# Final residual sums of a transformer layer: every third token tile on VectorE instead of GpSimd

### What does this kernel compute?

```python
x = x + _layernorm(_L0_attn_ref(_layernorm(x), w_qkv, w_out))
x = x + _layernorm(_L0_ffn_ref(_layernorm(x), ...))   # (z - mean) / sqrt(var + 1e-5), over 1024
```

### What does the change do?

For tiles 2, 5, 8, 11 and 14, ScalarE adds the shift to the residual `x1b` in place of norming `zin`, and VectorE makes `zin * rstd + x1b` in one pass. VectorE issues that pass two tiles behind its statistics, after the shift of the tile between (for tile 14: after the shift of tile 15). GpSimd adds the other 11 tiles. The sync queue waits on one semaphore for each of the two engines, and stores in the order of the tiles as before.

```diff
@@ sp_moe
-            e.wait_ge(out_ok, tt + 1)
+            if tt % 3 < 2:
+                e.wait_ge(out_ok[0], tt - tt // 3 + 1)
+            else:
+                e.wait_ge(out_ok[1], tt // 3 + 1)
@@ pool_moe
-            e.wait_ge(x1_in[tt // 4], 64)
-            e.wait_ge(zn_ok, tt + 1)
-            e.tensor_tensor(x1b[tt][:, :], x1b[tt][:, :], zin[tt][:, :], OP.add).then_inc(out_ok, 1)
+            if tt % 3 < 2:
+                e.wait_ge(x1_in[tt // 4], 64)
+                e.wait_ge(zn_ok, tt + 1)
+                e.tensor_tensor(x1b[tt][:, :], x1b[tt][:, :], zin[tt][:, :], OP.add).then_inc(out_ok[0], 1)
@@ act_norm
-        e.activation(zin[tt][:, :], zin[tt][:, :], AF.Identity, scale=frr[:, tt:tt + 1],
-                     bias=fmr[:, tt:tt + 1]).then_inc(zn_ok, 1)
+        if tt % 3 < 2:
+            e.activation(zin[tt][:, :], zin[tt][:, :], AF.Identity, scale=frr[:, tt:tt + 1],
+                         bias=fmr[:, tt:tt + 1]).then_inc(zn_ok, 1)
+        else:
+            e.wait_ge(x1_in[tt // 4], 64)
+            e.activation(x1b[tt][:, :], x1b[tt][:, :], AF.Identity, scale=1.0, bias=fmr[:, tt:tt + 1]).then_inc(zn_ok, 1)
@@ dve_moe
             if tt >= 1:
                 dve_mean(e, tt - 1)
+            if tt >= 2 and (tt - 2) % 3 == 2:
+                dve_out(e, tt - 2)
         dve_mean(e, NT - 1)
+        dve_out(e, NT - 2)
+
+    def dve_out(e, tt):
+        e.wait_ge(zn_ok, tt + 1)
+        e.scalar_tensor_tensor(x1b[tt][:, :], zin[tt][:, :], frr[:, tt:tt + 1], x1b[tt][:, :], OP.mult, OP.add).then_inc(out_ok[1], 1)
```

More of the change, by code:

```diff
@@ L1047, in build_nc @@
     x1_in, z_in = [sem(f"x1{i}_in") for i in range(C)], [sem(f"z{i}_in") for i in range(NT)]
-    zv_ok, zi_ok, zm_ok, zn_ok, out_ok, out_st = sem("zv_ok"), sem("zi_ok"), sem("zm_ok"), sem("zn_ok"), sem("out_ok"), sem("out_st")
+    zv_ok, zi_ok, zm_ok, zn_ok, out_ok, out_st = sem("zv_ok"), sem("zi_ok"), sem("zm_ok"), sem("zn_ok"), [sem("outp_ok"), sem("outv_ok")], sem("out_st")
     def b8(t, n=NT):
```

### What did one profiled run look like?

The page is one execution under the profiler, slowest core; times in us unless marked ns, Lnnn a source line. Parts: engine busy times, 40 slices in busy tenths (PEclk is TensorE's granted clock), DMA queues, the critical chain, the costliest instruction groups (busy, mean ns, idle before and its releaser), DMA issues.

```text
span 1937.0 us, 29220 instructions; the slowest of 8 cores (1898.3 to 1937.0 us)
## 1 busy us (share of the span) xinstructions
PE 1554.0 (80%) x8168; PEld 764.6 (39%) x8168; DVE 1197.5 (62%) x2066; ACT 742.6 (38%) x1383; POOL 608.9 (31%) x493
## 2 busy tenths in 40 slices
PE   3777868777788887763999899789879899999950
PEld 1333334334344443442444444344434344444420
DVE  5455666655666667456666576566646566767537
ACT  1244555445456665750223233222222223323215
POOL 3000000000000001001465465455525465656417
PEclk9888998888889998865999999999989899999875
DMA  9999999999999997581556853988898794562177
GB/s 182 140 125 120 127 133 137 132 138 144 143 135 137 137 137 153 215 196 65 109 83 193 183 83 79 301 211 218 216 229 243 197 317 93 125 221 37 23 242 306
DMA packets 98392, 310.21 MB, mean 160 GB/s; under 512 B 40704, under 2 KB 46848, under 8 KB 90304
## 3 DMA queue, kind: packets, MB, share of 16 engines
q0 software_dynamic: 78352, 244.73, 68.4%
q1 hardware_dynamic: 19888, 63.62, 9.8%
HBM read 951.88 MB, written 116.92 MB: 552 GB/s over the span
## 4 chain that ended last, share of the span: by engine, by line
PE 30%; DMA 13%; POOL 4%; issue 3%; DVE 2%; DVEq 1%; ACT 1%; POOLq 0%; ACTq 0%; SPq 0%
PE psU L1210 19%; PE psY L1231 9%; DMA wupa<-wub,dni 9%; DMA wdn<-wdb,dni 4%; POOL wdn L1087 1%; PE psV L1220 1%; POOL x1b L1153 1%; POOL wupc L1087 1%; PE psV L1190 1%; POOL xtm L1091 1%; POOL b1bc L1087 1%; DVEq L1494 0%; DMA zt<-ysb,sidx 0%; PE psY L1167 0%; DVEq L1378 0%
## 5 line engine op out<-in xcount | busy, mean ns | idle before, releaser
L530 DVE TENSOR_REDUCE mxv<-psS 128x1 f32<-128x512 f32 (+1 forms) x448 | 252.3, 574 | 192.5 <-PE psS L888 96.2
L1210 PE MATMUL psU<-wupa,xfm 128*128 128x512 bf16 x1248 | 293.9, 390 | 59.8 <-DMA wupa<-wub,dni 58.3
L1246 ACT ACTIVATE gt<-gt 128x512 f32<-128x512 f32 x156 | 98.2, 630 | 595.1 <-DVE gt L1467 595.1
L731 ACT ACTIVATE attnT<-psTT 128x512 bf16<-128x512 f32 x448 | 223.0, 506 | 224.5 <-PE psTT L914 105.2
L1231 PE MATMUL psY<-wdn,hf 128*128 128x512 bf16 x1248 | 299.4, 383 | 7.7 <-DMA wdn<-wdb,dni 5.5
L1210 PE MATMUL psU<-wupc,xfm 128*128 128x512 bf16 x1248 | 286.6, 383 | 0.0
L1467 DVE TENSOR_TENSOR gt<-psU,b1bc 128x512 f32<-128x512 f32 x156 | 107.8, 691 | 257.1 <-PE psU L1210 255.2
L819 PE MATMUL psPP<-t1fm,wqk 128*128 128x512 bf16 x512 | 204.7, 423 | 32.5 <-DVE kaug L523 22.0
L453 POOL TENSOR_SCALAR xre<-xre,ost 128x1024 f32<-128x1024 f32 x12 | 34.1, 2843 | 599.6 <-ACT ost L772 599.6
L1511 DVE COPY wupc<-wupc 128x8192 bf16 x76 | 174.6, 2297 | 64.9 <-DMA wupc<-wuc,sti 38.1
L911 PE MATMUL psTT<-qaug,kaug 128*128 128x512 bf16 x448 | 161.5, 361 | 65.4 <-ACT attnT L731 34.0
(11 more groups left out here) (281 smaller groups left out, 2095.6 us busy)
## 6 DMA issues: line engine op xcount, KB each, us to landing
wub<-wua POOLq DMA_DIRECT2D x8, 4096.0 KB, 383.3
wdb<-wdn POOLq DMA_DIRECT2D x8, 4096.0 KB, 425.6
xln<-x SPq DMA_DIRECT2D x18, 512.0 KB, 13.7
zt<-xln SPq DMA_DIRECT2D x16, 512.0 KB, 13.3
x1b<-x SPq DMA_DIRECT2D x16, 512.0 KB, 11.2
zin<-zt SPq DMA_DIRECT2D x16, 512.0 KB, 12.1
y<-x1b SPq DMA_DIRECT2D x16, 512.0 KB, 2.7
xre<-x SPq DMA_DIRECT2D x14, 512.0 KB, 20.2
```

What stands on the lines that cost most here:

```text
L530: e.tensor_reduce(mxv[:, m:m + 1], psS[:, b0:b0 + w], AX.X, OP.max).then_inc(mx_ok, 1)
L731: e.activation(attnT[:, (u % NA) * W + qs:(u % NA + 1) * W], psT[u % 2][:, qs:512], AF.Exp).then_inc(p_ok, 1)
L1210: mm = e.matmul(psU[n % 2][:, g * 512:(g + 1) * 512], xfm[b % 2][:, kc * B:(kc + 1) * B], w[:, w0 + kc * 1024 + g * 512:w0 + kc * 1024 + ( ...
```

### How fast was the old version?

| | us |
|---|---|
| median of 3 runs | 1936.7 (1934.24 to 1936.83) |
| the profiled execution | 1938.53 |
| its span, slowest core (5) | 1937.0 |
| spans of the cores | 1898.3 to 1937.0 |
| PE busy | 1554.0 (80%) |
| DVE busy | 1197.5 (62%) |
| ACT busy | 742.6 (38%) |
| POOL busy | 608.9 (31%) |
| POOL x1b add, 16 times, last 50 us | 37.1 |

### What happened to the run time?

The edit cost 0.75% of the run time.

| | before | changed kernel |
|---|---|---|
| median of 10 runs | 1937.24 us | 1953.27 us |
| ratio to the kernel before | | 1.0075, 95% interval 1.0047 to 1.0103 |
| the profiled execution, span of its slowest core | 1937.0 us (core 5) | 1949.2 us (core 1) |
| stretch from the first add's start to the last add's end | 43.3 us on seven cores, 37.0 on core 2 | 50.4 us on five cores, 46.8 on cores 1, 2 and 6, where the shift of tile 1 slipped in ahead of the first add |
| latest start of a core's last scatter into `zt` | 1873.8 us | 1882.3 us |

The kernel is slower by 0.75%, some 14.5 us; the forecast was slower by 4 us, 1934 to 1945, so the side was right and the size was not.

A forecast was written before the change was run, and what follows sets the result against it. The final norm was taken as bound by GpSimd's adds holding VectorE's shifts. Terms 13.2, 4.2, about 26.6 and 5.1 sum to 49.1 us against 45, so 4.2 us longer: 1941 us, range 1934 to 1945.

The forecast's parts named there:

- a slow loop in which each add holds the next shift: Final norm of 16 tiles: without GpSimd backlog, each add holds VectorE's shift, the norm waits; one tile costs 3.83 us.
- the slip of tile 4: Final norm: at tile 4 the shift slips in ahead of a late add, as before; shift 6 after 4.2 us more.
- the other side of its range: Final norm: no slip at tile 4, giving 1943 us.
- a group of three tiles takes 9.4 us: Final norm: 3.83 us after each of two added tiles, about 1.8 after the VectorE tile; 6.9 back to back.
- hides inside the hold: Final norm: each new 1024-column VectorE pass, estimated 1.2 us, is hidden while the shift is held by an add.
- The step from the stretch to the time: Whole kernel: first shift to last add's end grows from 45 to 49.1 us, so 4.2 us longer, 1941 us.
- the loss would turn if the adds started over 0.17 us later: Adds of tiles 1, 7, 10, 13: second shifts slip past, 2.1 us each, about 1933 us; faster 0.12, same 0.36.

### Why the prediction had the side right and the size wrong

**The main cause.** The change makes the final stretch, from the first add on GpSimd to the end of the last, longer: 50.4 us in place of 43.3 on most cores. A one-column shift on VectorE with two tensor inputs is held until GpSimd's running add ends (up to 2.17 us in place of 0.16), the next ScalarE norm waits for the shift, and GpSimd, with a third of its adds gone, no longer has a backlog to hide that under. Shown: with the shift made by an instruction with one tensor input, nothing else touched, the same changed kernel's stretch is 36.05 us, and the mean span of its eight cores is 13 us shorter (1919.9 against 1932.8). The edit also changes the kind of the instruction, and no run separates that from the number of inputs. This cause accounts for about 7 of the 14.5 us that the ratio gives; the rest stays open, as the step on the whole time below says. The Trainium skill says it under "SBUF — State Buffer", section "Who interferes with whom": a VectorE instruction with two SBUF inputs contends with a GpSimd instruction that reads SBUF, and the one issued second blocks until the first is done. The trace agrees, for the shift (2.17 us) and for the EPS add with one input (0.15 us in the midst of an add).

**That GpSimd, with fewer adds, falls back into a slow loop in which each add holds the next shift, one tile in 3.83 us: right.** The adds stand alone in pairs 3.83 us apart, with 1.5 and 3.6 us idle before them, in place of a block of twelve.

**That the slip of tile 4 comes again: wrong, 1.4 us.** In the kernel before, the add of tile 4 starts 0.3 us late, so the next shift is issued ahead of it and is free, and the adds behind run back to back. The forecast took this late start as tile 4's, and put 4.2 us from the shift of tile 4 to that of tile 6. The late start goes with the place in GpSimd's program: before and after, it is the fifth add that has it. The changed kernel's fifth add is of tile 6, where the next shift is issued 0.9 us behind the add's start and not 0.17, so nothing slips. From the end of the shift of tile 4 to that of tile 6 it took 5.65 us (core 0, 1901.86 to 1907.51), and the 0.3 us is lost on top. The forecast had named this outcome, at 1943 us, as the other side of its range.

**That a group of three tiles takes 9.4 us: mis-sized, 9.74 measured.** The forecast's terms, 3.83 twice and 1.8, make 9.46. In them a shift that is not held was taken to release its norm as soon as a held one does. But ScalarE first makes the next tile's Ln and Exp (Exp from 1923.82 us, behind a shift issued at 1923.40 and done by 1923.56), so the norm starts 0.37 us behind such a shift and 0.10 us behind a held one. That is 0.27 us for each of the four groups. From the first add, the stretch was put at 47.4 us (49.1 less 1.65 from shift to add) and was 50.4: 1.4 us for the slip, 0.3 for the late start and 1.1 for the groups, and the small rest is rounding and the last tiles.

**That the wide pass on VectorE (`zin * rstd + x1b`) hides inside the hold: half right.** A pass takes 1.28 us, as estimated (1.2), and the hold behind it is shorter for it (1.19 us against 2.17). But its worse effect is to delay the next shift into an add. In the kernel before with the five adds left out, and so with no passes, pairs of adds do slip through, and the stretch is 40.6 us; the passes, with the ScalarE adds that feed them, cost the other 9.8.

**The step from the stretch to the time: wrong, and this puts the measured time outside the range.** The 4.2 us by which the stretch was to grow were added to the earlier time, as if nothing else of the slowest core's time could differ. Even the measured 7.0 us would give 1943.7, inside the range; the time was 1953.3. Timed again the ratio was 1.0052 against 1.0075, some 10 us. The mean span of all eight cores rose by 7.8 us there, where the stretches give 7.4, so the change's own share is about 7 us; what the slowest core has above it was not traced to the change, and its cause stays open. In the profiled executions the slowest core's span grew by 12.2 us: its last scatter started 7.7 us later than on the slowest core before, the first add 1.1 us later behind that scatter, and the adds took 3.4 us more (it is one of the three cores with 46.8). The cores' median of that scatter's start stood still. The range (11 us wide) left no room for this, though the cores of one execution of the kernel before already lie 39 us apart.

**That the loss would turn if the adds started over 0.17 us later, behind the issue of the next shift: the mechanism right, the price too high.** With four tiny memsets ahead of six adds, which made them 0.15 us later, nothing turned (50.7 us). With twelve, which put the adds behind the issue of the shift, the stretch fell to 40.9 us, though 72 instructions were added. A group took 8.02 us in place of 9.74, 1.7 us less where 2.1 were forecast.

### What carries over to other kernels?

Before work is taken off an engine that runs back to back, look at what its backlog hides: here five adds of 2.3 us, simply left out, saved 2.8 us of 11.6. Where a tiny VectorE instruction takes as long as the GpSimd instruction beside it, count its tensor inputs: the same arithmetic with one tensor and a per-partition scalar took 0.21 us and made the stretch 6.4 us shorter before the change and 14.3 after it. With that edit in both kernels the move of the five tiles itself gains 0.9 us (36.9 to 36.05). The time of the slowest core could tell neither from the kernel before (ratios 0.9987 and 0.9993, both intervals across 1); the mean core spans were 4.2 and 5.1 us shorter. And where two engines race by tenths of a microsecond, a sum of durations doesn't tell who wins; work out the order of the issues for every tile, not one.

### What did the runs show of the hardware that was not expected?

- With a per-partition scalar as its second factor, the shift is not held though it reads a second small operand: 211 to 215 ns for all 16, adds running beside several of them.
- The hold works both ways. In the changed kernel with the free shift, the last add, issued during a wide VectorE pass, took 2.66 us against 2.34, and the pass, issued during the add before, 1.63 us against 1.28:

```profile
1919.13 2.34 POOL L1157 TENSOR_TENSOR x1b<-x1b,zin 128x1024 f32<-128x1024 f32 x1 [0.89 <-ACT zin L1275]
...
1920.92 1.63 DVE L1515 SCALAR_TENSOR_TENSOR x1b<-zin,frr,x1b 128x1024 f32<-128x1024 f32 x1 [0.87 <-ACT x1b L1279]
1922.09 2.66 POOL L1157 TENSOR_TENSOR x1b<-x1b,zin 128x1024 f32<-128x1024 f32 x1 [0.62 <-ACT zin L1275]
```

- Of GpSimd's adds in the final stretch, the fifth starts 0.3 us late in kernels with different tiles there (tile 4 before, tile 6 after, and tile 6 with five adds left out). It isn't the count of adds that decides. With four memsets ahead of six of the adds the fifth add isn't late: 3.57 us idle before it, as before the third and the seventh, where without memsets it is 3.87 against 3.56 (core 6 with four memsets):

```profile
1923.19 2.34 POOL L1160 TENSOR_TENSOR x1b<-x1b,zin 128x1024 f32<-128x1024 f32 x1 [3.57 <-ACT zin L1278]
```

  With twelve memsets the first add of every core has a gap of 0.23 us behind them in which it waits for nothing that the profile shows (core 6):

```profile
1899.15 2.35 POOL L1160 TENSOR_TENSOR x1b<-x1b,zin 128x1024 f32<-128x1024 f32 x1 [0.23 <-issue]
```

  If the two waits ahead of each add are counted as instructions, the fifteenth of this part fits all of these kernels as the late one. With four memsets it is a wait, so no add shows it. What it is was not tried.
- Memsets of one column on GpSimd overlap: each of the 72 took 0.096 us, but a row of twelve only 0.41 us, one starting some 0.03 us after another. The forty at the kernel's start do the same (0.093 us each, 1.2 us busy for all). Delays made of them have to be measured, not added up.
